# Output product moved out of the scan into the route; the copies that spread B and C moved from VectorE to ScalarE

## The diff under test

- The output product leaves the scan. `y`, gated and not yet scaled, is stored by SyncE to a buffer in HBM (`y_scan`, 256 KB per tile), and the scan no longer loads x nor writes `attn`.
- The sum of the squares of y was four matmuls with a column of ones, behind the output product. Now GpSimd adds the four blocks of squares to one (`square_half_sums`), and one matmul (`square_sums`) in another place of TensorE's order sums it. `rms` is kept for all tiles.
- In the scan SyncE's round starts with the wait for the tile's gated y (before: for the layer input of two tiles earlier), and the four stores of blank rows follow the store of y.
- `move_bc` goes from VectorE, behind the convolution's silu, to ScalarE, between `keep_b` and `spread`.
- In the route SyncE loads y tile by tile, TensorE computes the output product (`project_out`, three groups ahead of the first transposes, later one group per round), ScalarE computes the layer input (`layer_input`), and VectorE multiplies by `rms` and adds (`attention`).
- Constants that only the scan uses are released behind it, and x has three buffers in the route instead of two.

```diff
@@ -438,13 +438,15 @@
             with sp.Fori(0, NT // 2) as it:
                 for q in range(2):
                     n = 2 * it + q
-                    sp.wait_ge(s["xl"], done(n, 2))
-                    sp.dma_start(xin[:, q], x_tiles[:, bass.ds(n, 1), :].rearrange("p a b -> p (a b)")).then_inc(s[f"x_loaded{q}"], 16)
+                    sp.wait_ge(s["y_gated"], done(n))
+                    sp.dma_start(y_scan[bass.ds(n, 1)].rearrange("a p c -> (a p) c"), y[:, q]).then_inc(s[f"y_stored{q}"], 16)
 
                     for j in range(4):
                         sp.dma_start(blank_rows[bass.ds(4 * n + j, 1)].rearrange("a p r -> (a p) r"),
                                      kept["fill"][0:112].rearrange("p a b -> p (a b)")).then_inc(s["filled"], 16)
             sp.wait_ge(s["filled"], 16 * 4 * NT + LEAD)
+            for q in range(2):
+                sp.wait_ge(s[f"y_stored{q}"], 16 * (NT // 2) + LEAD)
...
@@ -546,31 +548,24 @@
                                             start=True, stop=True)
                 last.then_inc(s[f"s{j}"], 1)
 
-            def project_out(n, q):
-
-                pe.wait_ge(s["y_gated"], done(n))
-                pe.wait_ge(s["attn"], done(n, 1))
-                for b in range(XB):
-                    last = nc.tensor.matmul(pc[:, 0:H], y[:, q, b * 128:(b + 1) * 128], c["w_out"][:, b, :],
-                                            start=(b == 0), stop=(b == XB - 1))
-                pe.wait_ge(s["y_sq"], done(n))
-                for b in range(XB):
-                    last = nc.tensor.matmul(pc[:, H:H + 1], ysq[:, q, b * 128:(b + 1) * 128], c["ones"][:, 0:1],
-                                            start=(b == 0), stop=(b == XB - 1))
-                last.then_inc(s["out_done"], 1)
+            def square_sums(n, q):
+
+                pe.wait_ge(s["y_sum"], done(n))
+                pe.wait_ge(s["ms_eps"], done(n, 1))
+                nc.tensor.matmul(pc[:, 0:1], ysum[:, q], c["ones"][:, 0:1], start=True, stop=True).then_inc(s["sq_done"], 1)
 
             def tile_round(n, q, ahead=2, behind=True):
 
                 if ahead > 0:
                     project_xbc(n + 1, 1)
                 decay_sums(n, q, (0, 1))
-                if behind:
-                    project_out(n - 1, 1 - q)
                 token_sums(n, q)
                 decay_sums(n, q, (2, 3))
                 within_chunks(n, q, (0, 1))
                 if ahead > 0:
                     project_gate(n + 1)
+                if behind:
+                    square_sums(n - 1, 1 - q)
                 within_chunks(n, q, (2, 3))
                 if ahead > 0:
                     turn(n + 1, 1 - q)
...
@@ -620,6 +615,18 @@
                 nc.scalar.activation(th[:].rearrange("p a b -> p (a b)"), acc[:].rearrange("p a b c -> p (a b c)"),
                                      ACT.Tanh, scale=0.5).then_inc(s["conv_tanh"], 1)
 
+            def move_bc(n, q):
+                xbc = cv[:, q].rearrange("p a b c -> p a (b c)")
+                act.wait_ge(s["xbc"], done(n))
+                act.wait_ge(s["y_off1"], done(n, 2))
+                for b in range(2):
+                    ct = xbc[NS:2 * NS, XB, HALF * b:HALF * b + HALF].rearrange("p (a b) -> p a b", a=2)
+                    nc.scalar.activation(cx[NS * b:NS * b + NS, q, :, b, :], ct, ACT.Copy)
+                    bt = xbc[0:NS, XB, HALF * b:HALF * b + HALF].rearrange("p (a b) -> p a b", a=2)
+                    last = nc.scalar.activation(brep[NS * b:NS * b + NS, q],
+                                                bt[:, :, None, :].to_broadcast([NS, 2, HQ, CH]), ACT.Copy)
+                last.then_inc(s["moved_bc"], 1)
+
             def keep_b(n, q):
                 act.wait_ge(s["turned_bc"], done(n))
                 act.wait_ge(s["s1"], done(n, 2))
...
@@ -642,28 +649,22 @@
 
             def token_exps(n, q):
                 act.wait_ge(s["e_sum"], done(n))
-                act.wait_ge(s["out_done"], done(n, 2))
+                act.wait_ge(s["y_sum"], done(n, 2))
                 nc.scalar.activation(et[:, q], pd[:], ACT.Exp).then_inc(s["e_exp"], 1)
-
-            def layer_input(n, q, it):
-                act.wait_ge(s[f"x_loaded{q}"], 16 * it + 16 + LEAD)
-                act.wait_ge(s["attn"], done(n, 2))
-                nc.scalar.activation(xl[:, q], xin[:, q], ACT.Identity, bias=res["nbias"][:, bass.ds(n, 1)],
-                                     scale=res["rstd"][:, bass.ds(n, 1)]).then_inc(s["xl"], 1)
 
             def squares(n, q):
                 act.wait_ge(s["y_gated"], done(n))
                 nc.scalar.activation(ysq[:, q], y[:, q], ACT.Square).then_inc(s["y_sq"], 1)
 
-            def tile_round(n, q, it, ahead=2):
+            def tile_round(n, q, ahead=2):
...
@@ -699,9 +701,17 @@
                                                    c["until32"][:, None, :].to_broadcast([128, HG, CH]), ALU.mult)
                 last.then_inc(s["masked_dA"], 1)
 
+            def square_half_sums(n, q):
+
+                pool.wait_ge(s["y_sq"], done(n))
+                nc.gpsimd.tensor_tensor(half_sum[:], ysq[:, q, 0:2 * TILE], ysq[:, q, 2 * TILE:], ALU.add).then_inc(s["y_half"], 1)
+                pool.wait_ge(s["y_half"], done(n))
+                pool.wait_ge(s["sq_done"], done(n, 2))
+                nc.gpsimd.tensor_tensor(ysum[:, q], half_sum[:, 0:TILE], half_sum[:, TILE:], ALU.add).then_inc(s["y_sum"], 1)
+
             def rms(n, q):
                 pool.wait_ge(s["ms_eps"], done(n))
-                nc.gpsimd.tensor_tensor(small[:, q, 1:2], small[:, q, 0:1], c["minus_half"][:, 0:1], ALU.pow)\
+                nc.gpsimd.tensor_tensor(res["rms"][:, bass.ds(n, 1)], small[:, q, 0:1], c["minus_half"][:, 0:1], ALU.pow)\
                     .then_inc(s["rms"], 1)
 
             stage(0, 0)
...
@@ -709,10 +719,12 @@
             with pool.Fori(0, NT // 2 - 1) as it:
                 for q in range(2):
                     n = 2 * it + q
+                    square_half_sums(n, q)
+                    stage(n + 2, q)
                     rms(n, q)
-                    stage(n + 2, q)
-            rms(NT - 2, 0)
-            rms(NT - 1, 1)
+            for n in (NT - 2, NT - 1):
+                square_half_sums(n, n % 2)
+                rms(n, n % 2)
 
         @block.vector
...
@@ -819,64 +819,52 @@
                     .then_inc(s["y_gated"], 1)
 
             def mean_square(n, q):
-                dve.wait_ge(s["out_done"], done(n))
-                nc.vector.tensor_scalar(small[:, q, 0:1], pc[:, H:H + 1], 1.0 / CI, EPS, ALU.mult, ALU.add)\
+                dve.wait_ge(s["sq_done"], done(n))
+                dve.wait_ge(s["rms"], done(n, 2))
+                nc.vector.tensor_scalar(small[:, q, 0:1], pc[:, 0:1], 1.0 / CI, EPS, ALU.mult, ALU.add)\
                     .then_inc(s["ms_eps"], 1)
 
-            def add_input(n, q):
-
-                dve.wait_ge(s["rms"], done(n))
-                dve.wait_ge(s["xl"], done(n))
-                nc.vector.scalar_tensor_tensor(res["attn"][:, bass.ds(n, 1), :].rearrange("p a b -> p (a b)"),
-                                               pc[:, 0:H], small[:, q, 1:2], xl[:, q], ALU.mult, ALU.add)\
-                    .then_inc(s["attn"], 1)
-
-            def tile_round(n, q, ahead=True, behind=True):
+            def tile_round(n, q, use, ahead=True, behind=True):
                 if ahead:
...
                     older_taps(n + 1, 1 - q, 0)
                 weigh(n, q, (0, 1))
                 if ahead:
                     older_taps(n + 1, 1 - q, 1)
-                if behind:
-                    mean_square(n - 1, 1 - q)
                 weigh(n, q, (2, 3))
                 if ahead:
                     silu_conv(n + 1, 1 - q)
-                    move_bc(n + 1, 1 - q)
-                if behind:
-                    add_input(n - 1, 1 - q)
                 if ahead:
                     scale_x(n + 1, 1 - q)
                     silu_gate(n + 1, 1 - q)
+                if behind:
+                    mean_square(n - 1, 1 - q)
                 decay_state(n, q, 0)
                 add_state(n, q, 0)
                 if ahead:
                     mask_cb(n + 1, 1 - q)
                 decay_state(n, q, 1)
-                scale_off(n, q)
+                scale_off(n, q, use)
                 add_state(n, q, 1)
                 gated_y(n, q)
 
             older_taps(0, 0, 0)
             older_taps(0, 0, 1)
             silu_conv(0, 0)
-            move_bc(0, 0)
             scale_x(0, 0)
...
@@ -885,8 +873,11 @@
         def sb(name, shape, dt=F32):
             return ctx.enter_context(nc.sbuf_tensor(name, shape, dt))
         s = {name: once("p3_" + name) for name in names.split()}
-        x_loaded = [once(f"p3_x_loaded{q}") for q in range(2)]
-        xin = sb("p3_x", [128, 2, GT, H])
+        X = 3
+        x_loaded = [once(f"p3_x_loaded{q}") for q in range(X)]
+        y_loaded = [once(f"p3_y_loaded{t}") for t in range(GT)]
```

(174 more changed lines are left out.)

## What the kernel has to compute

```python
y = (Y_diag + Y_off + D * Xh).reshape(b, t, 512) * silu(gate)
y = y * rsqrt(mean(y * y, -1) + EPS) * norm_weight     # norm_weight is folded into out_proj_w
out = einsum('bti,hi->bth', y, out_proj_w)             # 512 -> 256
attn = residual + out                                  # residual = layernorm(x)
x = x + layernorm(attn)
# then: router logits, softmax, top 6 of 64 experts, a shared expert, the 64 experts
```

## Where the time went without the edit

| | |
|---|---|
| time, median of 3 runs | 1730.94 us (1728.68 to 1733.36) |
| the profiled execution's own time | 1731.17 us |
| its span, first to last instruction | 1729.3 us |
| mean granted TensorE clock | 0.928 of full speed |
| PE (TensorE matmul) busy | 1444.2 us, 84% |
| DVE (VectorE) busy | 1172.8 us, 68% |
| ACT (ScalarE) busy | 784.8 us, 45% |
| POOL (GpSimd) busy | 655.5 us, 38% |
| last output-product work of the scan ends | 790.33 us |
| first instruction of the route (layer norm statistics) | 796.62 us |

### Its profile

One profiled execution on the slowest core, in us unless ns is written; L12 is line 12 of the kernel. 1 busy time (PEld: TensorE's weight loads), 2 busy tenths in 40 slices (PEclk: granted clock), 3 DMA queues, 4 the chain that ended last, 5 costly groups with the idle time before them and its releaser, 6 DMA issues. The chain is left out here.

```text
span 1729.3 us, 42722 instructions
## 1 busy us (share of the span) xinstructions
PE 1444.2 (84%) x11754; PEld 1125.1 (65%) x11755; DVE 1172.8 (68%) x4493; ACT 784.8 (45%) x2166; POOL 655.5 (38%) x680
## 2 busy tenths in 40 slices
PE   4749999999999999994667683089999999999797
PEld 3637777777777777762344451078888888888686
DVE  3348998999899989974788874256666666666122
ACT  3537666666666666652322320034445554555011
POOL 5221223322222223311457776544444444444100
PEclk9979999999999999985888886589999999999899
DMA  4131332222223332211123222265656555565685
GB/s 136 48 98 59 114 116 101 97 97 97 97 97 114 115 110 97 97 50 49 65 101 115 102 110 104 81 189 179 182 179 188 178 181 178 180 182 152 214 296 202
DMA packets 103878, 222.55 MB, mean 129 GB/s; under 512 B 18707, under 2 KB 62357, under 8 KB 103829
## 3 DMA queue, kind: packets, MB, share of 16 engines
q1 hardware_dynamic: 47056, 127.15, 23.0%
q0 software_dynamic: 20352, 57.37, 8.8%
q10 hardware_dynamic: 36420, 37.44, 8.1%
HBM read 97.51 MB, written 124.39 MB: 128 GB/s over the span
## 5 line engine op out<-in xcount | busy, mean ns | idle before, releaser
L1530 POOL DMA_INDIRECT y_rows<-p_y,p_to x228 | 218.6, 959 | 262.0 <-ACT p_y L1689 173.9
L1580 PE MATMUL p_y<-p_w,p_hT 88*128 x912 | 234.8, 379 | 0.0
L1324 POOL DMA_INDIRECT x_rows<-row,scatter_to x192 | 189.6, 987 | 100.1 <-issue 56.5
L1663 ACT ACTIVATE p_th<-p_h 128x176 f32<-128x176 f32 x230 | 72.9, 317 | 300.0 <-DVE p_picked L1617 199.4
L704 POOL TENSOR_TENSOR small<-small,c_minus_half 128x1 f32<-128x1 f32 x32 | 17.6, 550 | 494.6 <-DVE small L823 494.6
L1562 PE MATMUL p_h<-p_w,p_xT 128*128 x920 | 191.0, 330 | 11.3 <-issue 4.7
L640 ACT ACTIVATE xbd<-xdt 32x128 f32<-32x128 f32 x512 | 157.1, 307 | 68.5 <-DVE xdt L770 62.9
L1633 DVE SCALAR_TENSOR_TENSOR p_h<-p_th,p_h 128x176 f32<-128x176 f32 x230 | 77.6, 338 | 135.8 <-ACT p_th L1663 135.6
L1580 PEld LDWEIGHTS p_y<-p_w,p_hT 88*128 88x128 f32 x912 | 154.9, 190 | 12.4
L1562 PEld LDWEIGHTS p_h<-p_w,p_xT 128*128 128x128 f32 x920 | 138.2, 190 | 37.9 <-issue 32.4
L724 DVE SCALAR_TENSOR_TENSOR acc<-xw,c_conv_w,acc 128x128 f32<-128x128 f32 x480 | 146.8, 356 | 22.4 <-ACT acc L609 17.9
(11 more groups left out here) (252 smaller groups left out, 3029.0 us busy)
## 6 DMA issues: line engine op xcount, KB each, us to landing
x_rows<-fill SPq DMA_DIRECT2D x128, 479.5 KB, 5.2
p_xe<-x_rows ACTq DMA_DIRECT2D x234, 137.0 KB
p_y<-y_rows SPq DMA_DIRECT2D x32, 768.0 KB, 5.5
p_w<-in_w SPq DMA_DIRECT2D x128, 176.0 KB
p_x<-in_x SPq DMA_DIRECT2D x16, 512.0 KB, 3.8
xin<-in_x SPq DMA_DIRECT2D x32, 128.0 KB, 2.1
out<-p_res ACTq DMA_DIRECT2D x8, 512.0 KB, 3.2
y_rows<-p_y,p_to POOLq DMA_INDIRECT x228
```

The lines of the kernel that those rows point to most:

```text
L1324: nc.gpsimd.indirect_dma_start(tok["x_rows"], bass.IndirectOffsetOnAxis(ap=tok["scatter_to"][:, r, t, k:k + 1], axis=0), tok["row"][:, r, ...
L1530: pool.indirect_dma_start(y_rows, bass.IndirectOffsetOnAxis(ap=to[:, q], axis=0), ys[:, q], None)\
L1580: last = nc.tensor.matmul(ps_y[q % 2][:, 0:H], hT[:, q % 2, k * TILE:(k + 1) * TILE], w2[:, bass.ds(buffer, 1), k * H:(k + 1) * H].rearran ...
```

## Measured

Change in run time: +2.2%.

The changed kernel takes 1771.24 us (median of 4 runs, 1759.9 to 1776.6) against 1731.77 us: a ratio of 1.0221, 95% interval 1.0169 to 1.0274. It is slower, by 1.7 to 2.7%, where 1681 us was forecast.

The account below looks back on a forecast made before the run. The prediction took TensorE and VectorE, both nearly full in the scan, as the bound and the change as relieving both: 1731 us less 87 gained in the scan plus 37 given back makes 1681 us, range 1652 to 1714.

Parts of the forecast that it names:

- the term for VectorE: In each scan round, VectorE loses four copies (two of 0.94, two of 0.69 us) and a 0.48 us add, 3.7 us in all.
- TensorE's sum: In the scan, TensorE gets back about 2.8 us of each 20.4 us round, 87 us over 31 rounds.
- The price of the route: Time given back behind the scan and in the route: about 3, 16 and 18 us, 37 us in the sum.
- behind the scan (forecast 3): After the scan, about four 480 KB stores of blank rows trail it, costing about 3 us.
- to the first scatter (16): At the route's start, twelve output products precede the first transposes, partly hidden under the first normalisations: 16 us.
- in the later groups (18): Later in the route, VectorE's adds and TensorE's 8 us or so per group, partly hidden by GpSimd's scatters: about 18 us.
- the 3.8 us assumed: At the route's start, an output product's time per tile at the low clock, against 1.89 us in the scan.
- ScalarE stayed off the path: In the scan, ScalarE takes the copies, drops the layer input and, with some 7 us idle per round, does not pace it.
- the way to a slower kernel that it named: ScalarE's chain paces the scan, gaining only 37 us, while the route loses 55 us: 1749 us; slower overall given 0.08.

## Looking back

### Why the forecast failed

**The main cause.** The change moved one GpSimd task in time, by one line of the diff, for which the prediction has no term. In the kernel before, GpSimd's expansion of the decays waited for the mean square, which VectorE computes after its convolution taps; the changed order releases it with the squares of y, just ahead of the taps. VectorE's nine later taps then took 6.5 instead of 2.7 us in each round (some 0.5 us of it under GpSimd's new sums of squares). That ate all that the change had taken off VectorE, TensorE's freed 2.8 us became a wait, and the scan's round stayed at 20.45 us (before 20.42). With the GpSimd task put behind the mean square again, and all else of the change kept, the kernel took 1701.3 us instead of 1771.2, with a round of 18.36 us (TensorE then waits 1.15 us in a round for the expansion itself, a new limit that fits the 20 us still missing to the forecast). With its place kept and its multiplications cut to an eighth of the columns, it took 1676.9 us, with a round of 17.63 us. In the kernel before, the same early release made the same nine taps 6.1 us long; the copies fell from 3.25 to 0.95 us, and the time stayed (1737.7 against 1736.0 us).

**The step that failed** is the term for VectorE: that it loses four copies of 0.94 and 0.69 us and an add, 3.7 us in all. Those were times under GpSimd's work, not the copies' own: without the overlap they take 0.19 and 0.28 us, 0.95 us together. The other 2.3 us of 3.25 were a wait for GpSimd, which does not leave with the copies but goes where GpSimd goes. Without that relief of VectorE, the 2.8 us that TensorE got back could not shorten the round. The trace of the kernel before already showed it: in one round of the scan two equal copies to `brep` took 1.09 and 0.29 us, and in the first tile, where GpSimd had no work, the copies took

```profile
125.21 0.19 DVE L755 COPY cx<-cv 64x64 f32<-64x64 f32 x1
125.42 0.28 DVE L757 COPY brep<-cv 64x256 f32<-64x256 f32 x1
```

From 200 to 560 us VectorE was busy for 18.4 us per round before and 18.1 us after: it lost 0.3 us, not 3.7. With the copies alone moved in the kernel before, where the expansion stayed behind the mean square and lay on the weighing, the silu and a wait, VectorE did get 3.1 us less (15.3 us busy per round). So the term fails through GpSimd's move, which the prediction put at nothing.

**Why the taps and copies, and not the weighing.** Two taps under two GpSimd multiplications, in a narrow stretch of the changed kernel's timeline (VectorE, then GpSimd):

```profile
404.29 2.18 DVE L736 SCALAR_TENSOR_TENSOR acc<-xw,c_conv_w,acc 128x128 f32<-128x128 f32 x2
```

```profile
404.19 2.14 POOL L700 TENSOR_TENSOR v<-r_dAp,c_until 128x512 f32<-128x512 f32 x2
```

A tap then takes 1.09 us, about the length of one GpSimd instruction (1.07 us here), against 0.30 us alone. That looks like waiting out a whole instruction of the other engine, not like running at a lower rate: the small copy (0.19 to 0.95 us), the larger one (0.29 to 1.09 us), the tap and the state's decay (0.69 to 1.52 us) all grow by about 0.8 us, whatever their own length. It goes both ways. In the kernel before, the convolution's silu, with two inputs in SBUF, was issued at 404.34 us, while one GpSimd multiplication still ran and before the next; that next one took 1.63 us, against 1.03 us with VectorE idle:

```profile
404.34 1.03 DVE L744 SCALAR_TENSOR_TENSOR cv<-th,acc 128x640 f32<-128x640 f32 x1
404.66 1.63 POOL L698 TENSOR_TENSOR v<-r_dAp,c_until 128x512 f32<-128x512 f32 x1
```

Operations with one of their two inputs in PSUM did not change: a scaling took 0.68 us with the expansion running and without it, and a weighing 0.69 us in the kernel before, at 403.70 us, inside a GpSimd multiplication. The Trainium skill, page "SBUF — State Buffer", section "Who interferes with whom", says that a VectorE instruction with two SBUF inputs contends with a GpSimd instruction that reads SBUF, that copies can contend too, and that the shared port pair is an exclusive lock, kept by whichever issues first for its whole instruction (it says this last of VectorE's modes that use both ports). The trace agrees: taps 0.30 to 1.09 us, copies 0.29 to 1.09 us, and GpSimd's 1.03 to 1.63 us where VectorE came first. That the port is the mechanism was not tried by itself; that the overlap costs it was.

**TensorE's sum was right.** It was to get back 2.8 us of 20.4 us, which leaves 17.6 us; with the expansion cut short the round is 17.63 us, and that kernel's 1676.9 us is near the 1681 us forecast, though it leaves most of the expansion out. The price of the route was set at 37 us and came to 32 us: +2.7 us behind the scan (forecast 3), +20.0 us to the first scatter (16), +9.7 us in the later groups (18). That the second of these came out near is partly luck: the twelve output products at the route's start took 23.1 us, 1.9 us per tile at a granted clock of 0.91, not the 3.8 us assumed, and were done before the first transposes; VectorE lost 11.1 us waiting for the first four.

**ScalarE stayed off the path**, as the prediction said: the way to a slower kernel that it named, through ScalarE's chain of copies and spread, did not happen. ScalarE itself waited 4.3 us of each round for the taps, and putting the copies back on VectorE gave 1768.4 us, no difference in time to the changed kernel. In the kernel before, moving the copies alone gains 24 us (1712.0 against 1736.0 us); there they leave the stretch on which GpSimd works, and TensorE becomes the limit at 97% busy.

**A smaller part** of the profiled execution's 45 us is TensorE's clock. From 174 to 603 us every round takes 20.45 us, with the clock at 1.00 from 200 to 560 us; then four rounds of 24.2 us alternate with three of 20.1 us, 14 us more than seven at 20.45 us. A shorter first and last round (17.1 and 21.3 us, before 20.1 and 22.9 us) give some 5 us back. It is not the main cause: the round was already 20.45 us, and not 17.6, while the clock stood at 1.00. What sets off the drops is open.

### What to carry to other kernels

A VectorE duration read from a trace can hold a wait for GpSimd, as the copies' did (0.29 us of their own in 1.09 us); set the same operation side by side under and outside GpSimd's work before you count it as gained. When a change reorders GpSimd's tasks or changes the semaphore that releases one, ask which VectorE operations it will lie on: here the cheapest place tried was on operations that read PSUM and on VectorE's waits. A sum over one engine holds only if the next engine's work is freed too; check both with the overlap in mind.

### What the runs showed of the hardware

A task of about 5 us on GpSimd cost VectorE 3.4 us per round when it lay on taps with both inputs in SBUF (nine taps in 6.09 instead of 2.69 us, in the kernel before with the early release; 3.8 us in the changed kernel, with the sums of squares beside it). It cost 2.5 us when it lay on copies and a product with both inputs in SBUF (1.04 instead of 0.81 us for the convolution's silu), and 0.8 us when it lay mostly on PSUM readers and waits, all of that on one such product. GpSimd lost less: a multiplication takes 1.03 us with VectorE idle and 1.09 us over the taps; over silu and copies three of four take 1.04 to 1.09 us and one 1.63 us.

TensorE's granted clock (levels 1.2 and 2.4 GHz) stayed at 1.00 in the changed kernel for 360 us at 83% busy and then dropped at the same busy share. Two stretches of it, 580 to 602 and 602 to 622 us (columns: length, busy time and count of PE, PEld, DVE, ACT, POOL, then granted clock, DMA share, GB/s):

```profile
580.00:602.00 22.00, 18.50 (x236) 14.04 (x237) 19.64 (x36) 15.15 (x45) 6.95 (x8) 1.00 0.30 101
602.00:622.00 20.00, 16.85 (x199) 12.71 (x198) 15.76 (x30) 12.90 (x37) 6.94 (x8) 0.77 0.34 111
```

What TensorE did before the drop was what it had done for twenty rounds. In the kernel with the copies put back on VectorE (85% busy) the clock fell for a short while in every second round, 0.95 to 0.97 in the mean from 300 to 600 us. In the kernel before and in the other four runs (92 to 97% busy) it stayed at 1.00 from 200 to 650 us.
